# Layer 0's values of four batches by key, with a clearing transfer and twelve spreading transfers in place of products by head

## The chip, the cores and the metric

The kernel runs on one NeuronCore of a Trainium2 chip. The metric is the time of one execution in microseconds on the device. Everything is float32. The engines named below are TensorE (PE in the rows, its weight loads PEld), VectorE (DVE), ScalarE (ACT), GpSimd (POOL) and SyncE (SP, which here only issues transfers).

## What is computed

The reference is two layers over a batch of 8 sequences of 128 tokens with 128 features. Each layer is a cross-attention on a context of 77 rows, then a feed-forward part. Layer 0's attention is the one that matters here:

```python
q = bit_linear(x, wq).reshape(B, N, Q_HEADS, HEAD_DIM)
k = bit_linear(y, wk).reshape(B, S, KV_HEADS, HEAD_DIM)
v = bit_linear(y, wv).reshape(B, S, KV_HEADS, HEAD_DIM)
...
scores = jnp.einsum('bhgnd,bhsd->bhgns', q, k)
attn = jax.nn.softmax(scores, axis=-1)
out = jnp.einsum('bhgns,bhsd->bhgnd', attn, v)
```

There are 16 query heads and 8 key-value heads of 8 features, so the values of one context row are 64 numbers. After that come a normalisation, an output projection, a mixture of 8 experts (two per token), then layer 1 with a plain attention of 16 heads and a feed-forward part whose weights are mixed by a gate.

## The kernel before

The work is written out by hand for each engine, in order, with semaphores between engines. An attention layer runs over 16 steps, two per batch (a batch has two halves of heads), plus three steps of drain. In step i TensorE makes the scores of step i (`scores`, banks "s"), turns the maxima of the next batch in odd steps (`turn_maxima`), makes the scores from which the maxima of step i + 3 are taken (`scores_for_max`, bank "a"), turns the outputs of an earlier batch in odd steps (`turn_outputs`), multiplies the weights of step i - 1 with the values (`values`, L411, rows of line L427), and then does what the layer puts beside the step (`beside_layer0`, L618). ScalarE takes the exponential of each step's scores (L1025), VectorE the maxima (L1288), and both have a `beside_layer0` of their own (L1095, L1594). The helper `product` (L306) records all its matmuls at L310, `turn` (L299) all transposes at L303, `move` (L935) all plain moves out of PSUM at L938. Each fp32 matmul shows as two passes in the rows.

For four heads at once the keys are laid block by block: 4 x 77 = 308 rows in three chunks of 103 partitions. So the values must stand in `vm0` as [103 partitions, batch, chunk, side, 36 columns]: in the row of head h and key s, only the 8 columns of head h are not zero, and 4 further columns are the masks that add up the sums. In layer 0 this is made by head: the turned context is copied four times side by side into `y4` (`turned_context`, L940, on ScalarE), the product `context_values` (L340) multiplies each of the three chunks of 103 columns with the value weights, one batch at a time, beside the even steps (for batch i // 2 + 1), and `mask_values` (L1262) on VectorE multiplies with a 0/1 mask into `vm0`. `values` of a batch waits for that mask at its first half (L422).

Layer 1 does it in another way: a product by key (`values_by_key`, L346) gives [77 keys, batch, 128], ScalarE moves it to `vtok`, and SP copies it with six transfers per four batches (L788, `RUNS`: the pieces of the four heads' 77 keys that fall into one chunk, 77, 26, 51, 52, 25 and 77 partitions) into `vm1`, which GpSimd has cleared with memsets. Each piece copied is 8 numbers, 32 bytes.

SP issues, in this order: all 20 loads (L757 to L776), two transfers of zeros to DRAM (`slots_in`, L779, and `slots_out`, L781), layer 1's spreading transfers, later the expert weights of the tiles, the tiles' rows, and the output. Every wait on SP holds what is written after it.

Of the kernel before, what the change touches and what calls it, by code (L numbers as in the profile page):

```python
# [13 lines left out]
B, TOK, D = 8, 128, 128  # L14
NK = 77
# [69 lines left out]
Q0_TURN, Q0_MAKE = 4, 5  # L85

K0_LATE, K0_MASK = [2, 6], [3, 6]
POST_STEP = 2 * (WB - 1) + TURN_O

Q1_BACK, Q1_MAKE = [3, 6], [5, 9]  # L90
# [7 lines left out]
def build(nc, io):  # L98
    ctx = ExitStack()
    with ctx:  # L100
        def sb(name, shape, dt=F32):
            return ctx.enter_context(nc.sbuf_tensor(name, shape, dt))
# [46 lines left out]
        def wait_read(eng, key):  # L149

            eng.wait_ge(bank_free(key), place[key][2] + 1)
# [40 lines left out]
        def early_room(p, n):  # L192
# [22 lines left out]

        vtok = vm0[0:NK, :, :, :, :].rearrange("s b c g e -> s (b c g e)")[:, 0:B * D].rearrange(
            "s (b g e) -> s b g e", b=B, g=NGR)
        q2 = sb("q2", [128, HALVES, B * TOK])
        mx = sb("mx", [128, 3, HALVES, 128])
        p32 = sb("p32", [128, PRING, SIDES, NC * TOK])  # L220
# [77 lines left out]
        def _(pe):  # L298
# [41 lines left out]
            def context_values(b, ring):  # L340
# [2 lines left out]
                        lambda p: [(p[0:CH, c * 64:(c + 1) * 64], y4[:, b, c * CH:(c + 1) * CH],  # L343
                                    w0q[:, Z_V:Z_O]) for c in range(NC)])

            def values_by_key(i):  # L346
                product(("v1", i), "to"[i],
                        lambda p: [(p[0:NK, k * D:(k + 1) * D], y1T[:, b, :], w1[:, W_V:W_O])
                                   for k, b in enumerate(batches(i))])
# [61 lines left out]
            def values(layer, n):  # L411

                b, a = n // HALVES, n % HALVES
                key = (f"O{layer}", b)
                if n == 0:
                    pe.wait_ge(sem("sums_column"), NC * (layer + 1))
                if a == 0:
                    open_bank(pe, key, "o", signalled=False)
                    if layer:
                        pe.wait_ge(sem(f"spread_values{b // WB}"), 16 * len(RUNS))  # L420
                    else:
                        wait_read(pe, ("v0", b))  # L422
                wait_read(pe, (f"S{layer}", n))
                o = bank(key)
                for c in range(NC):
                    for r in range(SIDES):
                        ins = pe.matmul(o[64 * r:64 * r + VW, a * TOK:(a + 1) * TOK],  # L427
                                        vm[layer][:, b, c, a, r, :],
                                        p32[0:CH, n % PRING, r, c * TOK:(c + 1) * TOK],
                                        start=(c == 0), stop=(c == NC - 1), skip_group_check=True)  # L430
                ins.then_inc(sem("pv_done"), 1)
# [184 lines left out]
            context_values(0, "o")  # L616

            def beside_layer0(i):  # L618
                if i % 2 == 0 and i // 2 + 1 < B:
                    context_values(i // 2 + 1, "t" if i else "o")  # L620
                if i == 1:
                    turn_context(0, 1)
                if i == Q0_TURN:
                    turn_queries(0, 1)
                if i in K0_LATE:
                    keys0(K0_LATE.index(i), 1)
                if i == POST_STEP + 5:
                    turn_post0(0)
                if i == POST_STEP + 7:
                    values_by_key(0)  # L630
                if i == POST_STEP + 8:
                    turn_experts_half(0)
                    values_by_key(1)
                if i == POST_STEP + 9:
                    turn_experts_half(1)
                    idle_products(1)
# [115 lines left out]
        @block.sync  # L752
        def _(sp):
            def load(name, dst, src):
                sp.dma_start(dst, src).then_inc(sem("loaded_" + name), 16)

            load("y", y[:, :, :], io["ctx"].rearrange("b s d -> s b d"))  # L757
            load("w0", w0[:, :], io["w0"])
            load("x", x[:, :, :], io["x"].rearrange("b t d -> t b d"))
            load("const", const[:, :], io["const"])  # L760
            load("w1", w1[:, :], io["w1"])
            load("bias1", bias1[:, :], io["bias1"])
            load("rows", rows[:, :], io["rows"].partition_broadcast(128))
            load("router", router[:, :], io["router"])
            load("moe1", moe1[:, :, :], io["moe"].rearrange("e p f -> p e f")[:, :, 0:F0])
            load("moe2", moe[:, 1, :, :], io["moe"].rearrange("e p f -> p e f")[:, :, F0:2 * F0])
            load("sorter", sorter[:, :], io["sorter"])
            load("gate1", gate1[:, :], io["gate1"])
            load("gatec", gatec[:, :], io["gatec"])
            load("gate2", gate2[:, :], io["gate2"])  # L770
            load("gaug_b", gaug_b[:, :], io["gaug_b"])
            load("tb", tb[:, :], io["tb"])
            load("base0", base[0][:, :], io["base0"])
            load("base1", base[1][:, :], io["base1"])
            load("tw0", tw[0][:, :, :], io["tw0"])
            load("tw1", tw[1][:, :, :], io["tw1"])  # L776

            sp.wait_ge(sem("constants"), 2)
            sp.dma_start(slots_in[0:SLOTS, :].rearrange("(j p) d -> p j d", p=128),  # L779
                         zero.unsqueeze(1).to_broadcast([128, TILES, D])).then_inc(sem("slots_cleared"), 16)  # L780
            sp.dma_start(slots_out[SLOTS:ROWS_ALL, :].rearrange("(j p) d -> p j d", p=128),  # L781
                         zero.unsqueeze(1).to_broadcast([128, 2 * WB, D])).then_inc(sem("aside_cleared"), 16)

            sp.wait_ge(sem("v1_cleared"), NC)
            for i in range(WAVES):
                wait_read(sp, ("v1", i))
                for h, c, f0, f1 in RUNS:
                    sp.dma_start(vm1[f0 - c * CH:f1 - c * CH, i * WB:(i + 1) * WB, c, :, h * HD:(h + 1) * HD],  # L788
                                 vtok[f0 - h * NK:f1 - h * NK, i * WB:(i + 1) * WB, :, h * HD:(h + 1) * HD]).then_inc(
                                     sem(f"spread_values{i}"), 16)  # L790
            def tile_weights(j):
                g = [k for k in range(4) if TGROUPS[k] <= j][-1]
                e = sp.value_load(tile_u[0:1, j:j + 1], min_val=0, max_val=E0 - 1)
                sp.dma_start(tile_w[j % TBUF], io["moe"][bass.ds(e, 1), :, :].rearrange("e p f -> p (e f)")).then_inc(
                    sem(f"tile_weights{g}"), 16)


            sp.wait_ge(sem("slots_cleared"), 16)
            sp.wait_ge(sem("aside_cleared"), 16)
            sp.wait_ge(sem("tile_experts"), 1)  # L800
            for j in range(TGROUPS[2]):
                tile_weights(j)
            sp.wait_ge(sem("scattered"), 16 * 2 * WB)
            for g in range(3):
                j, j1 = TROWS[g], TROWS[g + 1]
                sp.dma_start(tile_x[:, j:j1, :], slots_in[128 * j:128 * j1, :].rearrange("(j p) d -> p j d", p=128)
                             ).then_inc(sem(f"tile_rows{g}"), 16)
            for j in range(TGROUPS[2], TBUF):
                tile_weights(j)
            for j in range(TILES):  # L810
                if j + TBUF < TILES:
                    wait_full(sp, ("ty", j))
                    tile_weights(j + TBUF)
                wait_read(sp, ("ty", j))
                sp.dma_start(slots_out[128 * j:128 * (j + 1), :], tile_y[j]).then_inc(sem("tiles_stored"), 16)

            wait_read(sp, "mb2")
            sp.dma_start(mb2_row, mb2[:, :]).then_inc(sem("mb2_out"), 16)
            sp.wait_ge(sem("mb2_out"), 16)
            sp.dma_start(attn[:, :, :], mb2_row.partition_broadcast(128)).then_inc(sem("mb2_spread"), 16)  # L820
            for b in range(B):
                wait_read(sp, ("out", b))
                sp.dma_start(io["out"][b], x[:, b, :]).then_inc(sem("stored"), 16)
            sp.wait_ge(sem("stored"), 16 * B)
# [109 lines left out]
        def _(act):  # L934
# [3 lines left out]
                act.activation(dst, src, ACT.Identity, bias=bias, scale=scale).then_inc(bank_free(key), 1)  # L938

            def turned_context(layer, i):  # L940
                key, n = (f"y{layer}T", i), HG
                if layer:
                    move(key, y1T[:, i * WB:(i + 1) * WB, :],
                         bank(key)[:, 0:WB * NK].rearrange("p (b s) -> p b s", b=WB))
# [150 lines left out]
            def beside_layer0(i):  # L1095
                if i == 1:
                    turned_context(0, 1)
                if i == 2:
                    round_queries(1)
                if i in K0_MASK:  # L1100
                    mask_keys0(K0_MASK.index(i), 1)
                if i == Q0_TURN:
# [91 lines left out]
        def _(dve):  # L1194
# [399 lines left out]
            def beside_layer0(i):  # L1594
                if i == POST_STEP + 3:
                    post_scales(0)
                if i % 2 == 0 and i // 2 + 1 < B:
                    mask_values(i // 2 + 1)
                if i == 0:
                    dequantise(lambda k: yq[:, k, :], "ctx0", batches(1), NK, "yq", 3)  # L1600
# [178 lines left out]
```

## Time and profile before

| | us |
|---|---|
| median of 3 runs | 232.47 |
| lowest and highest | 231.72, 232.52 |
| the profiled execution's own time | 232.75 |
| span of its instructions in the profile | 230.9 |
| TensorE, VectorE, ScalarE, GpSimd busy in the span | 212.4, 137.6, 111.4, 47.3 |

The busy time of TensorE is 92% of the span, but its matmuls are pipelined and their ends are modelled, so that a busy TensorE is not one at its peak. In a timeline row the columns are start, length, engine, line, operation, output and inputs, shape, count, and in brackets the idle time before with what ended it; no bracket means none. TensorE's granted clock is 1.00 in every stretch from 14 us on. Layer 0's attention runs from about 24 to 77 us.

### The profile page before, as it was taken

The page shows a single profiled execution, that of the slowest core. Times are in us where ns is not written, and L with a number is a line of the kernel's source. Part 1 is how long each engine was busy: PE and PEld are TensorE (multiplying, and loading weights), DVE is VectorE, ACT ScalarE, POOL GpSimd, SP SyncE. Part 2 cuts the span into 40 slices and gives each one's busy share as a digit, 9 for nine tenths or more (in the row PEclk, how much of TensorE's full clock was granted, in tenths as well). Part 3 has the DMA queues.
Part 4 walks back from the last instruction along what each step waited for, and adds up shares of the span by engine and source line. Part 5 has one row for each costly group of instructions (what it writes and reads, how often), then busy time and mean ns, then how long its engine had stood idle before and what let it go on. Part 6 is the DMA issues. An engine that isn't in the chain of part 4 may idle for free.

```text
span 230.9 us, 5020 instructions
## 1 busy us (share of the span) xinstructions
PE 212.4 (92%) x1835; PEld 162.3 (70%) x1835; DVE 137.6 (60%) x457; ACT 111.4 (48%) x257; POOL 47.3 (20%) x76
## 2 busy tenths in 40 slices
PE   0797999999998899999999999989999998999895
PEld 0673667576677668777685996656656776899894
DVE  5688766566887788577565233647735355555311
ACT  4588385453544643247724664444344545003362
POOL 1702000023303231017640004731300112040000
PEclk9999999999999999999999999999999999999999
DMA  6999940000000232003875321100000000020011
GB/s 196 290 362 424 380 138 3 0 3 0 3 0 4 18 24 16 0 1 119 276 220 172 106 69 46 49 26 0 0 4 3 0 0 3 1 91 3 13 37 45
DMA packets 25791, 18.16 MB, mean 79 GB/s; under 512 B 11566, under 2 KB 22942, under 8 KB 25511
## 3 DMA queue, kind: packets, MB, share of 16 engines
q1 hardware_dynamic: 25255, 16.79, 24.1%
q0 software_dynamic: 512, 1.05, 1.4%
q8 instruction: 15, 0.25, 0.4%
q14 instruction: 9, 0.07, 0.1%
HBM read 14.24 MB, written 3.28 MB: 76 GB/s over the span
## 4 chain that ended last, share of the span: by engine, by line
PE 81%; DVE 9%; ACT 3%; DMA 3%; issue 2%; SPq 1%; POOL 0%; ACTq 0%; DVEq 0%
PE ps_s L310 19%; PE ps_a L310 17%; PE ps_o L427 10%; PE ps_t L303 8%; PE ps_t L310 8%; PE ps_o L534 7%; PE ps_o L310 4%; PE ps_t L747 3%; DMA const<-in_const 3%; PE ps_o L571 2%; DVE mx L1288 2%; PE ps_s L316 2%; DVE st L1209 1%; DVE lin L1274 1%; ACT q L938 1%
## 5 line engine op out<-in xcount | busy, mean ns | idle before, releaser
L1025 ACT ACTIVATE p<-ps_s 103x768 f32<-103x768 f32 x32 | 25.9, 811 | 33.0 <-PE ps_s L310 33.0
L1288 DVE TENSOR_REDUCE mx<-ps_a 128x8 f32<-128x616 f32 x30 | 23.9, 797 | 17.8 <-PE ps_a L310 17.5
L427 PE MATMUL ps_o<-p,vm 103*36 103x128 f32 x384 | 27.1, 277 | 0.0
L427 PEld LDWEIGHTS ps_o<-p,vm 103*36 103x36 f32 x384 | 18.9, 112 | 8.6 <-issue 7.4
L534 PEld LDWEIGHTS ps_o<-moe,p 128*128 128x128 f32 x160 | 19.4, 192 | 3.8 <-issue 3.3
L534 PE MATMUL ps_o<-moe,p 128*128 128x128 f32 x160 | 20.0, 276 | 0.0
L1188 ACT ACTIVATE q<-ps_o,mb 128x128 f32<-128x128 f32 x32 | 9.1, 368 | 21.5 <-PE ps_o L310 14.9
L854 POOL TENSOR_SCALAR nin<-mv 128x2 f32<-128x2 f32 (+2 forms) x15 | 3.2, 214 | 66.6 <-DVE mv L1212 59.9
L855 POOL TENSOR_TENSOR rstd<-nin,neghalf 128x4 f32<-128x4 f32 (+3 forms) x18 | 15.9, 881 | 1.5
L938 ACT ACTIVATE linT<-ps_t 128x128 f32<-128x128 f32 (+2 forms) x26 | 9.8, 379 | 12.5 <-PE ps_t L303 12.5
L310 PE MATMUL ps_s<-q,kblk 64*103 64x128 f32 x192 | 14.4, 282 | 0.5 <-ACT p L1025 0.5
L310 PE MATMUL ps_s<-q,mw 64*103 64x128 f32 x192 | 14.5, 283 | 0.0
L310 PEld LDWEIGHTS ps_s<-q,kblk 64*103 64x103 f32 x192 | 11.3, 165 | 3.5 <-issue 3.0
L1435 DVE SCALAR_TENSOR_TENSOR x<-ps_o,cw,x 128x128 f32<-128x128 f32 x40 | 11.2, 343 | 3.8 <-PE ps_o L534 3.6
L310 PEld LDWEIGHTS ps_s<-q,mw 64*103 64x103 f32 x192 | 11.1, 165 | 2.3 <-issue 1.8
L918 POOL DMA_INDIRECT mid<-slots_out,slot_u x8 | 7.9, 984 | 23.3 <-DMA slots_out<-y 21.3
L310 PE MATMUL ps_a<-mw,q 64*128 64x308 f32 x60 | 11.2, 449 | 1.5 <-DVE mx L1288 1.4
L1297 DVE TENSOR_TENSOR q<-ps_t,q 128x256 f32<-128x256 f32 x16 | 6.8, 424 | 9.4 <-PE ps_t L303 9.2
L310 PE MATMUL ps_a<-kblk,q 64*128 64x308 f32 x60 | 11.3, 453 | 0.9 <-DVE mx L1288 0.6
L1033 ACT ACTIVATE oT<-ps_o 128x256 f32<-128x256 f32 x16 | 6.1, 384 | 10.0 <-PE ps_o L427 10.0
L310 PE MATMUL ps_a<-linT,moe 128*128 128x512 f32 x20 | 9.5, 597 | 0.0
L747 PE MATMUL ps_t<-mw,q 128*128 128x128 f32 x64 | 8.5, 278 | 1.0 <-DVE mw L1690 0.7
(218 smaller groups left out, 422.2 us busy)
## 6 DMA issues: line engine op xcount, KB each, us to landing
tw<-in_tw SPq DMA_DIRECT2D x2, 2048.0 KB, 12.3
mw<-in_moe SPq DMA_DIRECT2D x13, 256.0 KB, 3.2
moe<-in_moe SPq DMA_DIRECT2D x2, 1024.0 KB, 9.3
slots_in<-mw SPq DMA_DIRECT2D x1, 832.0 KB, 16.5
x<-in_x SPq DMA_DIRECT2D x1, 512.0 KB, 6.0
base<-in_base SPq DMA_DIRECT2D x2, 256.0 KB, 5.4
slots_out<-mw SPq DMA_DIRECT2D x1, 512.0 KB, 18.0
slots_out<-p SPq DMA_DIRECT2D x8, 64.0 KB, 2.1
```

The lines of the kernel that those rows point to most:

```text
L303: ins = pe.transpose(dst, src, ident[0:n, 0:n])
L310: ins = pe.matmul(out, lhsT, rhs, start=True, stop=True)
L427: ins = pe.matmul(o[64 * r:64 * r + VW, a * TOK:(a + 1) * TOK], vm[layer][:, b, c, a, r, :], p32[0:CH, n % PRING, r, c * TOK:(c + 1) * TOK ...
L534: ins = pe.matmul(p[:, k * D:(k + 1) * D], hT[:, n % 2, c, k * TOK:(k + 1) * TOK], moe2[:, n % E0, c, :], start=(c == 0), stop=(c == CK0 - 1))
L747: ins = pe.matmul(p[:, 0:D], uT[:, b % 2, c, :], mw[:, 1, b, c * D:(c + 1) * D], start=(c == 0), stop=(c == CK1 - 1))
L855: pool.tensor_tensor(rstd[0:p, i, 0:n], nin[0:p, i, 0:n], neghalf[0:p, 0:n], ALU.pow).then_inc(sem("rstd"), 1)
L918: pool.indirect_dma_start(mid[:, pick, k, :], None, slots_out, bass.IndirectOffsetOnAxis(slot_u[:, pick * WB + k:pick * WB + k + 1], 0)).t ...
L938: act.activation(dst, src, ACT.Identity, bias=bias, scale=scale).then_inc(bank_free(key), 1)
L1025: act.activation(p32[0:CH, n % PRING, :, :], bank(key)[0:CH, :, 0:NC * TOK], ACT.Exp).then_inc(bank_free(key), 1)
L1188: ins = act.activation(uT[:, b % 2, c, :], bank(("u", b))[:, c * TOK:(c + 1) * TOK], ACT.Gelu_apprx_tanh, bias=mb1[:, c, b:b + 1])
L1288: dve.tensor_reduce(mx[:, b % 3, a, :].rearrange("t (r c) -> t r c", r=SIDES)[:, :, 32:32 + HG], bank(key)[:, :, 0:KEYS].rearrange("t r (h ...
L1435: ins = dve.scalar_tensor_tensor(out=x[:, b, :], in0=bank(("y", n))[:, k * D:(k + 1) * D], scalar=cw[:, w, k, e:e + 1], in1=x[:, b, :], op ...
```

## The change

Batches 0 to 3 keep the products by head. For batches 4 to 7, one product by key of four matmuls (77 keys x 64 columns each) is made in step 3, a move on ScalarE brings it to a new tile `vkey0`, and SP spreads it with twelve transfers, six runs for each of two sides, into `vm0`, whose columns for these batches a transfer of zeros clears first. Both stand on SP ahead of the two transfers of zeros to DRAM, each behind its own wait. `values` of batches 4 to 7 waits for all twelve. The turned context of batches 4 to 7 is moved once instead of four times.

```diff
+LATE_VALUES = 3
...
+        vkey0 = sb("vkey0", [NK, WB, SIDES, HG * HD])
...
+            def late_values():
+                wait_read(pe, ("y0T", 1))
+                product("v0k", "t",
+                        lambda p: [(p[0:NK, k * 64:(k + 1) * 64], y4[:, WB + k, 0:NK], w0q[:, Z_V:Z_O])
+                                   for k in range(WB)])
...
                     if layer:
                         pe.wait_ge(sem(f"spread_values{b // WB}"), 16 * len(RUNS))
+                    elif b >= WB:
+                        pe.wait_ge(sem("spread_late_values"), 16 * len(RUNS) * SIDES)
                     else:
                         wait_read(pe, ("v0", b))
...
             def beside_layer0(i):
-                if i % 2 == 0 and i // 2 + 1 < B:
+                if i == LATE_VALUES:
+                    late_values()
+                if i % 2 == 0 and i // 2 + 1 < WB:
                     context_values(i // 2 + 1, "t" if i else "o")
...
             load("tw1", tw[1][:, :, :], io["tw1"])
 
             sp.wait_ge(sem("constants"), 2)
+            sp.dma_start(vm0[:, WB:B, :, :, :].rearrange("s b c g e -> s (b c g) e")[:, :, 0:HG * HD],
+                         zero[0:CH, 0:HG * HD].unsqueeze(1).to_broadcast([CH, WB * NC * SIDES, HG * HD])).then_inc(
+                             sem("late_cleared"), 16)
+            sp.wait_ge(sem("late_cleared"), 16)
+            wait_read(sp, "v0k")
+            for h, c, f0, f1 in RUNS:
+                for r in range(SIDES):
+                    sp.dma_start(vm0[f0 - c * CH:f1 - c * CH, WB:B, c, r, h * HD:(h + 1) * HD],
+                                 vkey0[f0 - h * NK:f1 - h * NK, :, r, h * HD:(h + 1) * HD]).then_inc(
+                                     sem("spread_late_values"), 16)
+
+            sp.wait_ge(sem("constants"), 2)
             sp.dma_start(slots_in[0:SLOTS, :].rearrange("(j p) d -> p j d", p=128),
...
-                key, n = (f"y{layer}T", i), HG
+                key, n = (f"y{layer}T", i), 1 if i else HG
...
+                if i == LATE_VALUES:
+                    move("v0k", vkey0[:, :, :, :], bank("v0k")[0:NK, 0:WB * 64].rearrange(
+                        "s (b g e) -> s b g e", b=WB, g=SIDES))
                 if i in K0_MASK:
                     mask_keys0(K0_MASK.index(i), 1)
...
-                if i % 2 == 0 and i // 2 + 1 < B:
+                if i % 2 == 0 and i // 2 + 1 < WB:
                     mask_values(i // 2 + 1)
```

Here WB is 4, B is 8, NK is 77, CH is 103, NC is 3, SIDES is 2 and HG * HD is 32.

## Rows read from the trace of the kernel before

**Rows 1.** The chain that ended last: its shares of the span by engine.

```profile
PE 81%; DVE 9%; ACT 3%; DMA 3%; issue 2%; SPq 1%; POOL 0%; ACTq 0%; DVEq 0%
```

**Rows 2.** Timeline of TensorE, steps 6 and 9 to 11 of layer 0.

```profile
46.02 0.76 PE L310 MATMUL ps_t<-w0q,y 128*103 128x64 f32 x6
46.62 0.48 PE L310 MATMUL ps_o<-y,w0q 128*128 128x154 f32 x2
...
55.22 0.85 PE L427 MATMUL ps_o<-p,vm 103*36 103x128 f32 x12
56.00 0.91 PE L310 MATMUL ps_s<-q,mw 64*103 64x128 f32 x12
...
57.36 0.85 PE L427 MATMUL ps_o<-p,vm 103*36 103x128 f32 x12
58.14 0.76 PE L310 MATMUL ps_t<-w0q,y 128*103 128x64 f32 x6
58.83 0.91 PE L310 MATMUL ps_s<-q,mw 64*103 64x128 f32 x12
```

**Rows 3.** VectorE's mask products by their line: shortest, median, longest in ns.

```profile
L1265 DVE TENSOR_TENSOR vm<-ps_t,const x6: 357/358/359, 32.5 to 65.4; 103x192 f32<-103x192 f32 x6
```

**Rows 4.** Timeline of VectorE at the last mask product, step 12 to 13.

```profile
65.40 0.36 DVE L1265 TENSOR_TENSOR vm<-ps_t,const 103x192 f32<-103x192 f32 x1
66.04 0.42 DVE L1297 TENSOR_TENSOR q<-ps_t,q 128x256 f32<-128x256 f32 x1 [0.29 <-PE ps_t L303]
```

**Rows 5.** Timeline of TensorE at layer 1's product by key, and what follows it.

```profile
73.29 1.10 PE L310 MATMUL ps_t<-w,y1T 128*77 128x128 f32 x8
74.25 0.41 PE L303 MATMUL ps_t<-const,oT 128*128 128x128 f32 x2
```

**Rows 6.** Timeline of ScalarE, steps 3 to 4 (masks, exponential, turned queries), and TensorE's next scores.

```profile
34.41 1.59 ACT L964 ACTIVATE mw<-ps_o,const 128x154 f32<-128x154 f32 x4
36.84 0.81 ACT L1025 ACTIVATE p<-ps_s 103x768 f32<-103x768 f32 x1 [0.84 <-PE ps_s L310]
...
39.09 0.91 PE L310 MATMUL ps_s<-q,mw 64*103 64x128 f32 x12
39.20 0.60 ACT L938 ACTIVATE linT<-ps_t 128x512 f32<-128x512 f32 x1 [0.73 <-PE ps_t L303]
```

**Rows 7.** Timeline of SP: the context's load, the slots' clearings, layer 1's twelve transfers.

```profile
0.73 0.42 SPq L755 DMA_DIRECT2D mw<-in_ctx  x1
...
14.27 0.44 SPq L779 DMA_DIRECT2D slots_in<-mw  x1
14.76 11.29 SPq L781 DMA_DIRECT2D slots_out<-mw  x1
75.11 12.56 SPq L788 DMA_DIRECT2D vm<-vm  x12
```

**Rows 8.** Windows: the last two numbers are DMA share and GB/s.

```profile
24.00:26.00 2.00, 1.67 (x18) 1.07 (x18) 0.93 (x2) 0.81 (x1) 0.00 (x0) 1.00 1.04 442
26.00:27.00 1.00, 1.00 (x14) 0.93 (x15) 1.00 (x3) 0.00 (x0) 0.00 (x0) 1.00 0.76 315
...
28.00:31.00 3.00, 3.00 (x38) 1.90 (x36) 2.86 (x10) 1.53 (x3) 0.00 (x0) 1.00 1.12 340
```

**Rows 9.** DMA rates in slices of 0.1 us, from 76 to 80 and 78 to 82.

```profile
GB/s 0 0 0 0 0 0 0 4 42 45 54 52 54 52 53 37 6 33 44 42 10 0 0 0 1 15 16 13 12 15 15 16 16 16 16 16 16 16 16 16
...
GB/s 10 0 0 0 1 15 16 13 12 15 15 16 16 16 16 16 16 16 16 16 16 10 2 24 54 50 54 35 32 16 2 9 28 27 27 27 10 0 0 0
```

**Rows 10.** Layer 1's transfers by their line: shortest, median, longest issue in ns.

```profile
L788 SPq DMA_DIRECT2D vm<-vm x12: 768/858/1848, 75.1 to 86.8; - x12
```

**Rows 11.** Timeline of TensorE at its start.

```profile
10.49 2.26 PE L310 MATMUL ps_a<-y1T,w 128*128 128x308 f32 x4
12.54 2.03 PE L310 MATMUL ps_s<-y1T,w 128*128 128x308 f32 x4
...
17.71 1.88 PE L310 MATMUL ps_t<-linT,w0q 128*128 128x512 f32 x4
```

## The prediction, on record before the result was known

> **What bounds the kernel now.** I read the chain that ended last first: TensorE carries 81% of it [rows 1], so layer 0 is paced by TensorE's program order. The timeline of TensorE through steps 6 to 10 then shows what one by-head product costs. In step 9, which has none, the value products start at 55.22 and the next scores at 56.00, 0.78 us later. In step 10 the products at 57.36 are followed by the by-head product at 58.14 and by the scores at 58.83, so the product holds TensorE for 0.69 us [rows 2]. No gap is marked in these rows: what leaves TensorE's queue there is gained one for one, as long as nothing else becomes late. What may become late is the new path for batches 4 to 7, which runs over SP's queue, and for that I read SP's timeline, the rates of the DMA engines, and the six-and-six transfers that layer 1 already makes in the same form.
>
> **Removed.** Four by-head products (steps 6, 8, 10 and 12): 4 x 0.69 = 2.76 us of TensorE on the path [rows 2] (in step 6 the key product follows at 46.62, so there it may be 0.6). Four VectorE mask products of 0.358 us [rows 3]: VectorE follows TensorE here. The tightest place is step 12, where the last mask ends at 65.76 and the next addition begins at 66.04 [rows 4]; both it and TensorE's release of that addition move forward, so these masks are priced at nothing. The copy of the turned context shrinks to a quarter on ScalarE in step 1; it has slack there, so nothing.
>
> **Added in step 3.** One product by key, four matmuls with 77 stationary columns. The nearest rows are layer 1's own product by key, eight passes from 73.29 to 74.25, 0.96 us with twice the moving columns, and the by-head product, six passes in 0.69, 0.115 each [rows 2, 5]. I take 8 x 0.115 = 0.92. On ScalarE a move waits for that product ahead of the key masks and the exponential of step 4. The masks took 1.59 us from 34.41, with ScalarE then waiting 0.84 us for the scores [rows 6]. The product ends near 36.8, the move (0.4) and the masks end near 38.8, the exponential near 39.65 instead of 37.65. The scores of step 5 (39.09 + 0.92) need it by 40.0, and the turned queries (39.20 + 0.92 = 40.1) come behind it at 40.05. Both fit by 0.1 to 0.3 us, so nothing; without that cover, a few tenths. Without any wait the sum is 0.92 - 2.76 = -1.84 us.
>
> **The new wait.** The first value product of batch 4 sits in step 9, at 55.22 before. With 0.92 added and 2 x 0.69 removed ahead of it, TensorE reaches it at 54.8. It now waits for twelve transfers, these wait for the clearing transfer, and TensorE runs in order, so the rest of layer 0 is queued behind it, and ScalarE and VectorE behind TensorE.
>
> *When the clearing starts.* SP issues it where the clearing of the slots was issued, at 14.27 [rows 7]. All loads stand ahead on the same queue. The engines are at 442 GB/s until 26, drop to a 0.76 share in 26 to 27 and then move the slots' clearing at 340 GB/s [rows 8], so the queue is served in order and the new one starts near 27.0.
>
> *How many engines.* Layer 1's transfers have 77, 26, 51, 52, 25 and 77 partitions. The one with 51 moves at 16 GB/s, the one with 25 at 27, those with 77 and 52 at some 52 [rows 9]. By 3, 5 and 11 engines that is 5.3, 5.4 and 4.7 GB/s each: a transfer is dealt out evenly over the largest number of engines, up to 16, that divides its partitions. The clearing has 103 partitions, and 103 is prime: one engine.
>
> *How long.* It writes 103 x 24 = 2472 pieces of 128 bytes. A 32-byte piece costs 32 / 5.3 = 6.0 ns of an engine [rows 9]; a 512-byte piece of the slots' clearing costs 512 x 16 / 340 = 24.1 ns [rows 8]. These are the bounds, 14.8 and 59.6 us. A fixed part and a part by size through both points gives 9.6 ns at 128 bytes, 23.8 us, nearer the small end because the small end is also the one from on-chip memory to on-chip memory. Landing: 27.0 + 23.8 = 50.8, against 37.2 when the values by key are ready.
>
> The Trainium skill, DMA: Bandwidth & Descriptors, "Why small descriptors are slow (HBM only)", speaks for a cheaper clearing: transfers inside SBUF are said not to suffer from small pieces, 128-byte packets reaching 78% of the link's rate. The rows differ at 32 bytes (5.3 GB/s of an engine that loads at 442 / 16 = 27.6); by the page the clearing would take some 15 us and the sum would stay at -1.84.
>
> *The twelve transfers.* Bounds for one issue: 0.42 us, the load of the context with 77 partitions, and 0.858, the median of layer 1's twelve, which took 12.56 us together [rows 7, 10]. I take 0.858 + 0.04 between two, as they share memory, piece size and partition counts with the new ones. The last is issued 11 x 0.90 = 9.9 us after the first. Data of the first transfer of layer 1 flowed 1.7 us after its issue at 75.11 [rows 9, 10]; a quarter of the pieces adds 0.2. All landed: 50.8 + 0.1 + 9.9 + 1.9 = 62.7. TensorE waits 62.7 - 54.8 = 7.9 us. The slots' clearings, moved behind these on SP, start near 61 and end some 5 us later; they are wanted only when tiles are gathered past 100 us, so nothing.
>
> *After the wait.* TensorE stood still for longer than in any stretch after its start. At the start its passes of 308 columns took 0.51 us (10.49 to 12.54, four), and from 17.71 passes of 512 columns took 0.47 [rows 11], which would be 0.28 for 308: the first look like 1.2 GHz, the later like 2.4. If the clock falls in the wait, a stretch as long as the one at the start (8 to 14.4) at 45% loss costs 2.9 us; if it holds, nothing. No row is near, so I take the middle, 1.5.
>
> **Sum**: -1.84 + 7.9 + 1.5 = +7.6 us. The profiled execution took 232.75, so 240.3; the median of the runs is 0.28 lower, which makes the forecast 240.1.
>
> **The rivals.**
> 1. *No wait: faster.* If a 128-byte piece costs one engine 6.6 ns or less, the clearing lands by 43.1 and the transfers by 55.0. At the 6.0 of a 32-byte piece the landing is at 53.7 and TensorE never waits: 232.47 - 1.84 = 230.6. The same holds if the clearing is dealt out to more engines. For it: the short price comes from transfers of the same kind. Against: bytes count in every other row, and 16 GB/s for 51 partitions leaves little room for another way of dealing out. Chance 0.11.
> 2. *Short issues.* With 0.42 + 0.05 per issue the last goes out 5.2 us after the first, all landed at 58.0, a wait of 3.2 us, too short to put a price on the clock: 232.47 - 1.84 + 3.2 = 233.8. For it: every other transfer of SP that isn't held up is near 0.42. Against: none of the twelve of layer 1 is under 0.768, whatever its partitions. Chance 0.15.
> 3. *Heavy pieces.* At 24.1 ns the clearing lands at 86.6, the wait is some 44 us: about 276. The mean cost of 512-byte pieces that go to DRAM speaks against it. Chance 0.02.
>
> **How the numbers follow.** The forecast's case has 0.68, the rivals 0.11, 0.15 and 0.02; 0.04 stays for a wait that about cancels the gain. Inside the forecast's case, 8 to 11 ns a piece moves the landing by -4 and +3.5 us, and the clock by 1.5 either way: 235 to 245. The range 233.6 to 244.0 takes in the short issues and leaves out rivals 1 and 3 and the far end. Half a per cent (1.2 us) is about what a measurement of this kernel can tell from no change. Faster by more: 0.11; within: 0.05; slower by more: 0.84.
>
> **What would show it.** Right: the wait ahead of the value products of step 9 is TensorE's longest after its start and ends on a DMA; DMA engines move some 13 GB/s from 27 to about 51; SP's twelve issues start near 51 and take 10 to 11 us; ends of by-head products after step 4 are gone. Wrong: the clearing lands before 43, or its rate is several engines' worth; issues near 0.45 us; scores of step 5 or the key masks that wait for ScalarE; passes after the wait at their old length (the clock held).

## The result, and the profile after

The changed kernel took 240.19 us in the median of 6 runs (239.24 to 240.86), the kernel before 232.07 (6 runs, 231.64 to 232.52): 1.0333 times as long, with a 95% interval of 1.031 to 1.0356. Two of the six runs took 239.24 and 239.30 at a mean granted clock of 0.986, the other four 240.17 to 240.86 at 0.977 to 0.979. The profiled execution took 240.86 with a span of 239.0, against 232.75 and 230.9. Line numbers have moved: `product` is L313, `turn` L306, `values` L438, the new clearing L792 and the twelve transfers L799.

Where the time went is seen in the timeline of TensorE from step 8 to step 11, which answers to [rows 2]:

```profile
51.08 0.85 PE L438 MATMUL ps_o<-p,vm 103*36 103x128 f32 x12
51.87 0.91 PE L313 MATMUL ps_s<-q,mw 64*103 64x128 f32 x12
...
53.79 0.44 PE L306 MATMUL ps_t<-const,oT 128*128 128x128 f32 x2
62.49 1.50 PE L438 MATMUL ps_o<-p,vm 103*36 103x128 f32 x12 [8.27 <-issue]
63.92 1.61 PE L313 MATMUL ps_s<-q,mw 64*103 64x128 f32 x12
65.33 1.24 PE L313 MATMUL ps_a<-mw,q 64*128 64x308 f32 x4
66.49 1.50 PE L438 MATMUL ps_o<-p,vm 103*36 103x128 f32 x12
67.92 1.07 PE L313 MATMUL ps_s<-q,mw 64*103 64x128 f32 x12
68.93 0.44 PE L306 MATMUL ps_t<-const,mx 128*128 128x128 f32 x2
```

Two things stand here. The value products of step 9 come 8.27 us late. The row puts this down to "issue", which names no cause; the program waits there for the twelve transfers, and the views below show when these were issued and when their data moved. And when the products come they are slow: 62.49 to 66.49 is 4.0 us for a stretch that took 2.14 before (55.22 to 57.36). Between step 8's value products and the next scores there is now 0.79 us and no by-head product: the removed work is gone from its place.

SP's timeline, which answers to [rows 7], shows the chain that the wait hangs on:

```profile
14.44 0.85 SPq L792 DMA_DIRECT2D vm<-mw  x1
50.94 10.22 SPq L799 DMA_DIRECT2D vm<-vkey  x12
61.20 0.53 SPq L804 DMA_DIRECT2D slots_in<-mw  x1
61.78 0.99 SPq L806 DMA_DIRECT2D slots_out<-mw  x1
```

The clearing is issued at 14.44, and the first spreading transfer follows at 50.94, although the values by key were ready at 36.5 (below). The twelve take 10.22 us to issue, 0.825 in the median each against 0.858 in [rows 10], with a quarter of the pieces:

```profile
L799 SPq DMA_DIRECT2D vm<-vkey x12: 715/825/897, 50.9 to 60.3; - x12
```

The DMA rates in slices of 0.1 us from 60 to 64 us show the data of the last ones: the last group before the slots' clearing takes over at 62.2 ends near 62.1, and TensorE's products begin at 62.49.

```profile
GB/s 15 17 0 0 0 0 0 0 0 26 50 22 1 0 0 0 0 1 37 47 15 0 46 230 317 287 292 282 292 287 287 302 282 297 282 307 276 302 271 215
```

What the clearing does between 14.44 and 50.94 is in the DMA rates in slices of 0.1 us, first 26 to 30, where it begins, then 49 to 53 us, where it ends:

```profile
GB/s 492 328 164 328 328 492 328 328 164 328 328 0 0 6 14 178 341 14 14 13 14 13 14 14 13 14 14 13 14 13 14 14 13 14 14 13 14 13 14 14
```

```profile
GB/s 14 14 13 14 14 13 14 13 14 14 13 14 14 13 14 13 3 0 0 0 0 0 0 0 0 0 0 0 0 0 0 0 0 0 6 44 41 8 0 0
```

The loads end near 27, and then 13 to 14 GB/s flow without a break, where the slots' clearing had 340 [rows 8]. 2472 pieces of 128 bytes at 13.6 GB/s are 9.4 ns each and 23.3 us in all: 27.4 to 50.7. I read this as the rate of one engine; the trace does not name the engine, and the first and third experiments test it.

The windows of the changed kernel around the wait (sum, then busy time of TensorE, its weight loads, VectorE, ScalarE, GpSimd, then TensorE's granted clock, DMA share and GB/s) are these:

```profile
50.00:54.00 4.00, 4.00 (x48) 2.65 (x44) 2.15 (x6) 2.01 (x3) 2.61 (x3) 1.00 0.10 7
54.00:58.00 4.00, 0.23 (x2) 0.00 (x0) 1.99 (x6) 0.00 (x0) 1.37 (x2) 1.00 0.11 7
58.00:62.00 4.00, 0.00 (x0) 0.00 (x0) 0.00 (x0) 0.00 (x0) 0.00 (x0) 0.51 0.13 8
62.00:64.00 2.00, 1.51 (x14) 1.16 (x14) 0.00 (x0) 0.00 (x0) 0.00 (x0) 0.50 0.89 243
64.00:66.00 2.00, 2.00 (x16) 1.67 (x16) 0.00 (x0) 0.36 (x1) 0.00 (x0) 0.50 1.04 286
66.00:68.00 2.00, 2.00 (x18) 1.03 (x14) 1.32 (x4) 0.45 (x1) 0.00 (x0) 0.50 0.58 159
68.00:70.00 2.00, 2.00 (x18) 1.29 (x18) 1.64 (x5) 1.28 (x3) 0.00 (x0) 0.92 0.03 8
70.00:76.00 6.00, 6.00 (x80) 4.51 (x80) 4.91 (x18) 3.08 (x11) 1.21 (x2) 1.00 0.00 0
```

All engines stand still between 58 and 62, as they all hang on TensorE. TensorE has nothing to do from 54.2 on. Its granted clock is 0.50, that is 1.2 instead of 2.4 GHz, from 58 to about 68.3 (worked out from the 0.92 of 68 to 70), so for the first 6 us of work after the wait. In the same stretch the slots' clearings run, moved there by the change, at up to 286 GB/s: a second explanation of the slow passes that an experiment has to separate.

### The profile page after: what moved, and what is told of

Read it like the earlier page. It is cut to its first block, busy times and chain, and to the rows that moved or that the text cites. A ratio compares the mean times of both kernels' runs of the same rounds, so it can differ in the third digit from the quotient of the medians.

```text
span 239.0 us, 4996 instructions
## 1 busy us (share of the span) xinstructions
PE 212.9 (89%) x1819; PEld 162.3 (68%) x1819; DVE 136.2 (57%) x453; ACT 111.0 (46%) x258; POOL 47.3 (20%) x76
## 4 chain that ended last, share of the span: by engine, by line
PE 79%; DVE 8%; issue 5%; ACT 3%; DMA 2%; SPq 1%; POOL 0%; ACTq 0%; DVEq 0%
PE ps_s L313 19%; PE ps_a L313 16%; PE ps_o L438 10%; PE ps_t L306 8%; PE ps_o L545 7%; PE ps_t L313 7%; PE ps_o L313 4%; PE ps_t L760 3%; PE ps_o L582 2%; DMA const<-in_const 2%; PE ps_s L319 1%; DVE mx L1316 1%; DVE st L1237 1%; DVE lin L1302 1%; ACT q L963 1%
## 5 line engine op out<-in xcount | busy, mean ns | idle before, releaser
L438 PE MATMUL ps_o<-p,vm 103*36 103x128 f32 x384 | 28.4, 286 | 8.3 <-issue 8.3
L438 PEld LDWEIGHTS ps_o<-p,vm 103*36 103x36 f32 x384 | 19.7, 116 | 17.4 <-issue 15.7
L313 PE MATMUL ps_s<-q,mw 64*103 64x128 f32 x192 | 15.4, 295 | 0.0
L313 PE MATMUL ps_s<-q,kblk 64*103 64x128 f32 x192 | 14.4, 282 | 0.5 <-ACT p L1050 0.5
L313 PEld LDWEIGHTS ps_s<-q,mw 64*103 64x103 f32 x192 | 11.9, 175 | 2.9 <-issue 2.6
L313 PEld LDWEIGHTS ps_s<-q,kblk 64*103 64x103 f32 x192 | 11.3, 165 | 3.5 <-issue 3.0
L313 PE MATMUL ps_a<-mw,q 64*128 64x308 f32 x60 | 11.8, 469 | 1.6 <-DVE mx L1316 1.4
L313 PE MATMUL ps_a<-kblk,q 64*128 64x308 f32 x60 | 11.3, 453 | 0.7 <-DVE mx L1316 0.4
L313 PE MATMUL ps_a<-linT,moe 128*128 128x512 f32 x20 | 9.5, 597 | 0.0
L313 PE MATMUL ps_s<-linT,moe 128*128 128x512 f32 x20 | 9.4, 593 | 0.0
```

The costliest lines, as they stand in the source:

```text
L313: ins = pe.matmul(out, lhsT, rhs, start=True, stop=True)
```

## The experiments

My theory: the clearing runs on one engine because 103 is prime; it lands at 50.7; the twelve issues, 0.85 us apart, put the last landing just ahead of 62.49; TensorE waits, its clock falls. Rivals: the transfers are late by themselves or by the loads ahead of them, and not by the clearing's engine; the slots' clearings, not the clock, slow what follows; the masks on VectorE were part of the gain.

**A clearing over 128 partitions.** The tile gets 128 partitions, of which the kernel uses 103.

```diff
-        vm0 = sb("vm0", [CH, B, NC, SIDES, VW])
+        vm0_all = sb("vm0", [128, B, NC, SIDES, VW])
+        vm0 = vm0_all[0:CH, :, :, :, :]
...
-            sp.dma_start(vm0[:, WB:B, :, :, :].rearrange("s b c g e -> s (b c g) e")[:, :, 0:HG * HD],
-                         zero[0:CH, 0:HG * HD].unsqueeze(1).to_broadcast([CH, WB * NC * SIDES, HG * HD])).then_inc(
+            sp.dma_start(vm0_all[:, WB:B, :, :, :].rearrange("s b c g e -> s (b c g) e")[:, :, 0:HG * HD],
+                         zero[:, 0:HG * HD].unsqueeze(1).to_broadcast([128, WB * NC * SIDES, HG * HD])).then_inc(
```

> The clearing covers 128 partitions instead of 103; all else is the changed kernel. Theory (a transfer is dealt out over the largest divisor of its partitions up to 16): 3072 pieces over 16 engines, 192 each at 9.4 ns, landed near 29 us instead of 50.6; the twelve transfers then start when the values by key are moved, near 36.5, and have landed near 48.5, ahead of the value products of step 9 near 54; no wait, no fall of the clock, and the time of before less four by-head products and plus the product by key, 4 x 0.69 - 0.69 = 2.1 us: near 230.0. Rival (the loads ahead on SP's queue or the twelve transfers set the wait, not the clearing's engine): the clearing still lands late or the wait stays, 236 to 240.

Measured: 229.88 us, 0.9907 of the kernel before (0.9891 to 0.9923). Its windows from 27 to 36, then SP's timeline, then TensorE's at step 9:

```profile
27.00:28.00 1.00, 1.00 (x9) 0.50 (x6) 1.00 (x6) 0.81 (x1) 0.00 (x0) 1.00 1.30 225
28.00:29.00 1.00, 1.00 (x15) 0.68 (x14) 0.97 (x4) 0.00 (x0) 0.00 (x0) 1.00 1.31 141
29.00:30.00 1.00, 1.00 (x16) 0.92 (x18) 1.00 (x2) 0.43 (x1) 0.00 (x0) 1.00 0.48 55
30.00:36.00 6.00, 6.00 (x68) 4.14 (x65) 4.02 (x14) 3.46 (x7) 0.00 (x0) 1.00 0.02 4
```

```profile
36.82 10.45 SPq L800 DMA_DIRECT2D vm<-vkey  x12
```

```profile
54.03 0.44 PE L307 MATMUL ps_t<-const,oT 128*128 128x128 f32 x2
54.40 0.85 PE L439 MATMUL ps_o<-p,vm 103*36 103x128 f32 x12
55.18 0.91 PE L314 MATMUL ps_s<-q,mw 64*103 64x128 f32 x12
```

With a quarter more pieces to clear, the clearing's rate is down to its tail by 30 and ends near 30.5, instead of 50.7. That is later than the 29 expected: outside the loads' bursts the rate is 100 to 190 GB/s until 29.2, less than sixteen times 13.6, which is 218. The twelve transfers then wait for the values by key alone, and the value products of step 9 stand directly behind what is ahead of them. So without the long clearing the loss is gone, and the rest of the change is a gain of 2.2 us.

**The clearing as a memset on GpSimd**, behind its six small copies at the start, with no clearing on SP.

```diff
+            pool.memset(vm0[:, WB:B, :, :, :].rearrange("s b c g e -> s (b c g) e")[:, :, 0:HG * HD], 0.0).then_inc(
+                sem("late_cleared"), 1)
             inverse_root(("q0", 1))
```

> The clearing is a memset on GpSimd behind its copies of the sums' columns, near 12 us, and SP's queue has none. Theory: as with the clearing over 128 partitions, no wait in step 9, near 230.0, within 0.5 us of it. Rival (spreading transfers late by themselves, for instance since SP's queue is slow under the loads): a wait of several us stays in step 9, 234 to 238.

Measured: 230.30 us, 0.9924 (0.991 to 0.9939), the twelve transfers issued from 36.47 on. The transfers are not late by themselves, and how the tile is cleared in time does not matter.

**A clearing of 102 partitions and one of 1.**

```diff
+            for p0, p1 in ((0, 102), (102, CH)):
+                sp.dma_start(vm0[p0:p1, WB:B, :, :, :].rearrange("s b c g e -> s (b c g) e")[:, :, 0:HG * HD],
+                             zero[p0:p1, 0:HG * HD].unsqueeze(1).to_broadcast(
+                                 [p1 - p0, WB * NC * SIDES, HG * HD])).then_inc(sem("late_cleared"), 16)
+            sp.wait_ge(sem("late_cleared"), 32)
```

> The changed kernel with its clearing cut in two transfers, of 102 partitions and of 1. Theory (the largest divisor up to 16): 102 = 6 x 17 is dealt out over 6 engines, 408 pieces each, 3.8 us, at about 80 GB/s; both landed near 32; no wait in step 9, near 230. Rival (counts that are not a multiple of 16 go to one engine, or to few): still landed near 50 and a wait of 8 us, near 240.

Measured, in a single run: 230.19 us. One partition less in the transfer, and it moves at several engines' rate (slices of 0.15 us from 27 to 33 us; I take the values above 100 for the ends of the loads):

```profile
GB/s 39 149 40 149 55 159 155 47 67 173 61 61 61 59 56 50 53 61 59 67 70 75 78 63 55 55 55 54 55 54 55 55 55 38 20 14 14 14 14 13
```

Six engines at 13.6 would give 82, and the highest slice behind the loads is 78. Then four engines' worth, 55, holds from 30.6 to 31.9, and one engine's, 14, is left after 32.2. So the engines did not end together, and the clearing landed by 34, later than the 32 expected. That it was six engines is the rule's count, which the 78 bears out and the trace does not name. The count of 16 as such is not what matters: 102 is no multiple of it.

**The clearing twice, one after the other.**

```diff
+            for _ in range(2):
...
-            sp.wait_ge(sem("late_cleared"), 16)
+                sp.wait_ge(sem("late_cleared"), 16 * (_ + 1))
```

> The changed kernel with its clearing issued twice, the second after the first has landed. Theory (2472 pieces one after the other on one engine at 9.4 ns): the second lands 23.3 us of data and some 2 us of issue and start after the first, near 76; the wait in step 9 grows by 25 us, the time to about 265. Rival (the clearing is late since the loads ahead of it are, not by its own length): the second costs a few us, 242 to 245.

Measured, in a single run: 264.58 us, 24.4 more than the changed kernel. The twelve transfers start at 74.92, 24.0 later than at 50.94, and TensorE waits 31.72 us. The clearing's own length is the price, and it goes onto the time one for one. The clock, already down in the changed kernel, costs nothing more: the value products of steps 9 and 10 are 3.99 us apart.

**Six transfers instead of twelve**, both sides of a run in one. The clearing stays as it is, over 103 partitions; the tile of values is laid out with the sides ahead of the chunks.

```diff
-        vm0 = sb("vm0", [CH, B, NC, SIDES, VW])
+        vm0_flat = sb("vm0", [CH, B, SIDES, NC, VW])
+        vm0 = vm0_flat[:, :, :, :, :].rearrange("p b g c e -> p b c g e")
...
-                for r in range(SIDES):
-                    sp.dma_start(vm0[f0 - c * CH:f1 - c * CH, WB:B, c, r, h * HD:(h + 1) * HD],
+                sp.dma_start(vm0_flat[f0 - c * CH:f1 - c * CH, WB:B, :, c, h * HD:(h + 1) * HD].rearrange(
+                                 "s b g e -> s (b g) e"),
...
```

> The changed kernel, its clearing on one engine as it is, with both sides of a run in one transfer: six transfers of twice the pieces instead of twelve (the tile of values is laid out with the sides ahead of the chunks so that a transfer has three dimensions). Theory (an issue costs some 0.85 us whatever its pieces): the clearing lands near 50.7, the last issue starts 5 x 0.87 = 4.4 us later, all landed near 57.2; the wait in step 9 is near 3 us instead of 8.3, 5.2 less; if the clock then holds another 2.7 less: 232.3 to 235.0. Rival (the pieces or the engines set the pace of the twelve): the wait stays near 8 us and the time near 240.

Measured: 235.48 us, 1.0131 (1.0106 to 1.0156). SP's timeline, TensorE's, and a window:

```profile
50.60 5.25 SPq L799 DMA_DIRECT2D vm<-vkey  x6
```

```profile
57.41 1.50 PE L439 MATMUL ps_o<-p,vm 103*36 103x128 f32 x12 [3.58 <-issue]
58.84 1.61 PE L314 MATMUL ps_s<-q,mw 64*103 64x128 f32 x12
...
61.41 1.50 PE L439 MATMUL ps_o<-p,vm 103*36 103x128 f32 x12
```

```profile
58.00:60.00 2.00, 2.00 (x20) 1.62 (x17) 0.00 (x0) 0.00 (x0) 0.00 (x0) 0.50 1.03 283
```

Six issues take 5.25 us where twelve took 10.22: the price is by the issue, and twice the pieces in each hardly change it. The wait shrinks by 4.7 us and so does the time. The hope that the clock would hold in the shorter wait failed: after 3.58 us of standing still it is at 0.50 (the window above) as well, the two value products are 4.0 us apart again, and the time lies half a us above the expected range.

**Keeping TensorE at work in the wait.** 32 idle products into unused columns of the output's bank, ahead of the wait.

```diff
                     elif b >= WB:
+                        if b == WB:
+                            idle_products(32, bank(key)[:, 256:384])
                         pe.wait_ge(sem("spread_late_values"), 16 * len(RUNS) * SIDES)
```

> The changed kernel with 32 idle products of TensorE (0.22 us each by the idle products of layer 0's end, 7.0 us) into unused columns of the output's bank, ahead of the wait of step 9. The wait itself stays. Theory (the slow passes after the wait are the clock, which fell while TensorE stood still): granted clock 1.00 throughout, the two value products of steps 9 and 10 follow each other in 2.14 us as before instead of 4.0, and the time falls by some 2.7 us, near 237.5. Rival (the slots' clearings, which run over the DMA engines at 290 GB/s from 62 to 67 us, slow the passes): passes as slow as in the changed kernel, 240.2.

Measured: 237.69 us, 1.0241 (1.0223 to 1.0258), 2.5 less than the changed kernel. The timeline of TensorE and a window:

```profile
53.39 7.31 PE L319 MATMUL ps_o<-ones 128*128 128x128 f32 x64
62.02 0.85 PE L440 MATMUL ps_o<-p,vm 103*36 103x128 f32 x12 [1.32 <-DMA vm<-vkey]
...
64.16 0.85 PE L440 MATMUL ps_o<-p,vm 103*36 103x128 f32 x12
```

```profile
62.00:64.00 2.00, 1.98 (x28) 1.52 (x28) 0.00 (x0) 0.18 (x1) 0.00 (x0) 1.00 1.00 284
```

The two value products are 2.14 us apart, as before, while the slots' clearings run at 284 GB/s beside them. So the slow passes were the clock and not the transfers. From the value products of step 9 to layer 1's product by key it is 16.61 us here and 19.28 in the changed kernel, so the clock's price in the profiled executions was 2.7 us. And here the row of the wait names its cause: a DMA into `vm` from `vkey`.

**The masks back on VectorE**, as products into a tile that nobody reads, in the kernel with the clearing over 128 partitions.

```diff
+                if i % 2 == 0 and WB <= i // 2 + 1 < B:
+                    dve.tensor_tensor(spare_mask[:, :, :, :], vm0_masks, vm0_masks, ALU.mult)
```

> The kernel with the clearing over 128 partitions, plus four products on VectorE of the shape of the removed masks, 103x192, at their old places in steps 6, 8, 10 and 12, into a tile that nobody reads. Theory (VectorE is covered by TensorE there, the masks were worth nothing): within 0.3 us of the kernel without them. Rival (VectorE bounds steps 10 to 13, the masks were part of the gain): up to 4 x 0.36 = 1.4 us slower than it.

Measured: 229.63 us, 0.9898 (0.9878 to 0.9917), no slower than the 229.88 without them. The four masks' work on VectorE was worth nothing. (These products wait for nothing on TensorE, and TensorE does not wait for them, so what the old waits between the two cost is not in this run.)

**Five batches by key**, with the clearing over 128 partitions and six transfers; the by-head product and mask of batch 3 go as well.

```diff
+LATE_FROM = 3
+LATE_N = B - LATE_FROM
...
-                if i % 2 == 0 and i // 2 + 1 < WB:
+                if i % 2 == 0 and i // 2 + 1 < LATE_FROM:
                     context_values(i // 2 + 1, "t" if i else "o")
```

> Clearing over 128 partitions, six transfers instead of twelve, and the values of batches 3 to 7 by key (five instead of four: one more by-head product and mask gone, one more matmul by key, a fifth more pieces). Theory: the spread lands near 36.6 + 5.3 + 1.6 = 43.5, ahead of the value products of batch 3 in step 7 near 48.5; TensorE gains another 0.69 less 0.17: 0.5 us under the kernel with four batches and no wait, near 229.4. Rival (something else bounds step 4 once its by-head product is gone, such as the turned queries behind ScalarE): the same time as with four batches.

Measured: 229.51 us, 0.9884 (0.9868 to 0.9899). The six transfers are issued from 36.49 to 42.13, and the value products of step 7 run at 48.40 without a wait. It beats the kernel before by 1.2%. Against four batches with twelve transfers (229.88, runs of 229.73 to 230.3, measured at another time) the 0.4 us is near the 0.5 expected but about as large as the spread of the runs, so that step alone is not shown.

## Why the prediction was right, and where it was off

The forecast was 240.1 us and the measured median 240.19, and the mechanism was the one forecast: TensorE waits in step 9 behind the clearing and the twelve issues, and its clock falls. The closeness of the number is partly luck. While TensorE waits, what it gains or loses ahead of step 9 only makes the wait longer or shorter; the time is set by the landing, and by what follows. The landing came 0.2 us earlier than forecast, the clock cost 1.2 more, and 0.4 less was spent behind layer 0: together +0.6, which is the profiled execution's 240.86 against 240.3. The median then lay 0.67 below that execution, where 0.28 was allowed for.

*Removed and added.* The removed products gave 0.69 each, except in step 6: there it is 1.25 us from value products to scores (45.41 to 46.66) against 1.79, a gain of 0.54. (Step 10 falls into the slow stretch and is read from the kernel with the clearing over 128 partitions.) The product by key was sized too high, 0.92 from the 0.115 us of a by-head pass; it holds TensorE for 0.69. Its row in the changed kernel, and ScalarE's behind it:

```profile
35.30 0.77 PE L313 MATMUL ps_t<-w0q,y 128*77 128x64 f32 x8
35.99 0.91 PE L313 MATMUL ps_s<-q,mw 64*103 64x128 f32 x12
...
36.10 0.38 ACT L963 ACTIVATE vkey<-ps_t 77x256 f32<-77x256 f32 x1 [2.11 <-PE ps_t L313]
36.38 1.57 ACT L989 ACTIVATE mw<-ps_o,const 128x154 f32<-128x154 f32 x4
37.84 0.81 ACT L1050 ACTIVATE p<-ps_s 103x768 f32<-103x768 f32 x1
```

So the sum without a wait was -1.84, with these sizes it is -1.9, and the kernel with the clearing over 128 partitions measured -2.2 us. ScalarE's queue moved half as far as forecast: the exponential was to end 2.0 us later than before, at 39.65, and ended 1.0 later, at 38.65, 0.6 ahead of the scores that need it (39.26). That it costs nothing held, with more room than the 0.1 to 0.3 forecast. The masks' work at nothing: shown.

*The wait.* TensorE was forecast at step 9's value products by 54.8 and was there at 54.2, mostly as its whole loop began 0.5 us earlier in this execution (first scores at 23.32, before 23.84). That is not put down to the change: the kernel that clears twice has the same program up to 50 us, and its loop began at 23.83; in the other runs it began anywhere from 22.64 on. The clearing was to land at 50.8 on one engine at 9.6 ns a piece: it did at 50.7 and 9.4. A fixed part and a part by size gave the right place between the two bounds here; one size does not show that the line holds for others, as its upper end goes to DRAM. The issues were forecast at 0.90 apart, and were 0.85 (first at 50.9, last at 60.3). All were to land by 62.7; the products began at 62.49. Wait: 7.9 forecast, 8.27 measured. One reading in the forecast was off: the rate of 52 GB/s was divided by 11 engines for 77 and for 52 partitions, but by its own rule 52 partitions go over 13, which gives 4.0 GB/s each. So the rate of an engine is not the same for every count; for the single engine of the clearing this did not matter.

The Trainium skill (DMA: Bandwidth & Descriptors, "Why small descriptors are slow (HBM only)") says that transfers from SBUF to SBUF do not suffer the penalty of small pieces, with a 1 MB remote DMA as its example, whose 128-byte packets still reach 78% of the link. The trace differs: the clearing moved its 128-byte pieces inside SBUF at 13.6 GB/s on one engine, half of the 27.6 that an engine had under the loads (442 / 16 [rows 8]).

*The clock.* Sized too low: 1.5 us as the middle of 0 to 2.9. The first stretches after the wait took 4.00, 1.43 and 1.01 us where the same work took 2.14, 0.78 and 0.83 before, together 2.7 more; keeping TensorE at work gave back 2.5. The upper bound, taken from the start of the kernel, came nearer. But that the start ran at 1.2 GHz was read from the length of its passes alone: the profile of the kernel before gives a granted clock of 1.00 from 8 to 14 us too, so why the first passes are long stays open. The sentence in the second rival that a wait of 3.2 us is too short to put a price on the clock was wrong in kind: with six transfers the wait was 3.58 and the clock fell all the same.

*The balance* in the two profiled executions: loop begun earlier -0.5, product by key +0.7, by-head products -0.5 - 3 x 0.69 = -2.6, wait +8.3, clock +2.7, together +8.6. Layer 1's product by key is at 81.77 against 73.29, +8.5, and the spans differ by 8.1; the remaining 0.4 lies in small differences behind layer 0 that are not explained.

*The rivals.* The faster one needed 6.6 ns a piece or more engines; clearing 128 partitions made about that kernel, 229.9 against its 230.6. Short issues did not occur: none of the twelve was under 0.715.

## What to carry to other kernels

Work out how many DMA engines a transfer will run on before putting it in a chain: here a clearing of 128 partitions moved at up to 190 GB/s, one of 102 at up to 78, and one of 103 at 13.6, so that 2472 small pieces took 23 us. A transfer that replaces compute is priced by its whole chain of clearing, issue and landing, set against the moment at which the bounding engine reaches it; here it was free ahead of that moment, behind it every us counted, and the clock that fell during the wait was paid on top. What TensorE saves ahead of such a wait is lost in it. The small transfers cost by the issue here, so a layout that lets two be one is worth a try.

## What the runs showed of the hardware that was not expected

An issue of the spreading transfers cost 0.72 to 0.90 us with 4 pieces per partition, 0.77 to 1.04 with 16 in ten of layer 1's twelve, and some 0.87 with 8 (5.25 us for six), while the context's load of 77 partitions took 0.42 [rows 7]: neither pieces nor the number of partitions explain the difference. Both ends in SBUF is what these slow ones share, and the clearings, with both ends there, took 0.85 and, over 128 partitions, 0.75. But the clearing of `slots_out`, which goes to DRAM, took 0.99, so the reason stays open; it was not tried by itself.

A wait of 3.58 us took the granted clock to 0.50 just as waits of 8.27 and 31.72 did, and each time the value products of the two steps behind it were 4.0 us apart. From the value products of step 9 to layer 1's product by key it was 19.29, 19.28 and 18.99 us: in these three executions the price of the fall hardly depended on the length of the wait. With the wait of 1.32 us behind the idle products the clock stayed at 1.00.
